# Handover from attention to experts: order of logits, weight transposes and slots, a normed copy on GpSimd, and unread fill products

## What was changed

- PE issues the logits chunk by chunk between the transposes of the last norm ahead of the experts (`norm_T(logits(l))`), and in layer 2 the attn_w products in the same way (`norm_T(attended)`). In both, one fill product follows each of the first three transposes of a chunk.
- Fill products are added: 8 ahead of the last projection of attention in layers 1 and 2, 14 behind it in all three, 14 between the two norms of layer 2.
- `hres` is written by GpSimd, 16 instructions from a wait on the second variance on; DVE writes `xh` alone. DVE waits for GpSimd by chunk (`h_ready`), takes `hres` statistics behind each chunk's add, and updates x behind the second norm instead of ahead of it.
- PE's transposes of attn_w and gate_w, and ACT's copies of them, come ahead of the first norm of that handover.
- ACT copies the first 8 groups of expert weights ahead of the route's exponential. PE's three parts are 0 to 8, 8 to 22 and 22 to 24.
- DVE computes the rows from the slots ahead of the first two stagings, and ahead of its waits for loaded and copied weights.
- Two semaphores are merged into others (`cap_waited` becomes `gp_waited`, `masked_bk_ready` becomes `bvs_ready`).

```diff
@@ GpSimd
+                if l == 2:
+                    g.wait_ge(sem("var_ready"), sq_before[plan.index(("both", "x"))] + 2)
+                    g.sem_inc(sem("gp_waited"), 1)
+                    for j in range(NT):
+                        g.tensor_scalar(hres[:, j, :], x[:, j, :], mv[:, j, 0:1], rstd[:, j:j + 1],
+                                        ALU.subtract, ALU.mult).then_inc(sem("h_ready"), 1)
@@ VectorE, normalise
-                    if kind == "both":
-                        own(v.tensor_scalar(outs[1][:, j, :], src[:, j, :], mv[:, j, 0:1], rstd[:, j:j + 1],
-                                            ALU.subtract, ALU.mult))
@@ VectorE, experts: the computation from slots_mm to slots_ready is moved up
-                v.wait_ge(sem("loaded_experts"), 16 * N_PAR[l])
                 if l == 1:
                     v.sem_inc(sem("y_taken"), 2)
+                v.wait_ge(sem("slots_mm"), l)
+                slot_token = slot_of[:, 0:nq]
...
+                v.sem_inc(sem("slots_ready"), 1)
+                v.wait_ge(sem("loaded_experts"), 16 * N_PAR[l])
                 if l == 2:
                     v.wait_ge(sem("wexpT_ready"), 3 * E)
                 stage(0, 0)
                 stage(0, 1)
@@ VectorE, layer 2 between attention and experts
-                    normalise(x, D, "both", [xh, hres], NT - 2)
+                    normalise(x, D, "both", [xh], NT - 2)
                     own.wait()
                     for c in range(NC):
+                        v.wait_ge(sem("h_ready"), 4 * c + 4)
                         v.wait_ge(sem("attw_mm"), c + 1)
                         own(v.tensor_tensor(hres[:, 4 * c:4 * c + 4, :], hres[:, 4 * c:4 * c + 4, :],
                                             ps[:, 4 + c % 2, :].rearrange("p (j d) -> p j d", d=D), ALU.add), "hres_ready")
-                    own.wait()
+                        own.wait()
+                        statistics(hres, range(4 * c, 4 * c + 4))
+                    normalise(hres, D, "one", [xh], NT)
                     own(v.scalar_tensor_tensor(x[:, :, :], hres[:, :, :], gates[:, 6:7], x[:, :, :], ALU.mult, ALU.add))
-                    normalise(hres, D, "one", [xh])
@@ ScalarE, experts
+                if l == 2:
+                    expert_weights(0, 8)
                 s.wait_ge(sem("route_sub"), l)
...
                 if l == 2:
+                    expert_weights(8, 24)
@@ TensorE
+                        if each and k < 3:
+                            dense(3, 1)
                     ins.then_inc(sem("norm_T"), 1)
+                    if each and c > 0:
+                        pe.wait_ge(sem("norm_feature"), feature + c)
+                        each(c - 1)
...
                     outputs_T(NG - 1)
+                    dense(3, 8)
...
+            def logits(l):
+                def chunk(c):
+                    for j in range(4 * c, 4 * c + 4):
+                        ins = pe.matmul(ps[:, 7, E * j:E * j + E], xnT[:, P * j:P * j + P], gw[l][:, :],
+                                        start=True, stop=True)
+                    if c == NC - 1:
+                        ins.then_inc(sem("logits"), 1)
+                return chunk
+            def attended(c):
+                if c == 0:
+                    pe.wait_ge(sem("prep2_ready"), 1)
+                if c >= 2:
+                    pe.wait_ge(sem("hres_ready"), c - 1)
...
-                    expert_weights_T(8, 16)
+                    expert_weights_T(8, 22)
...
-                    expert_weights_T(16, 24)
+                    expert_weights_T(22, 24)
...
-                norm_T()
                 if l == 2:
                     pe.transpose(ps[:, 7, 0:P], attw[:, :], ident[:, :])
                     pe.transpose(ps[:, 7, P:P + E], gwn[:, :], ident[0:E, 0:E]).then_inc(sem("prep2_T"), 1)
...
+                dense(3, 14)
+                if l == 2:
+                    norm_T(attended)
+                    dense(3, 14)
+                norm_T(logits(l))
                 experts(l)
```

More of the change, by code:

```diff
@@ L1512, in experts, with expert_weights @@
                 fetch_table(ACT.Exp)
+                def expert_weights(lo_n, hi_n):
+                    t = table(2)
+                    for n in range(lo_n, hi_n):
+                        s.wait_ge(sem("wexp_T"), n + 1)
+                        s.copy(t[:, n // 3, F * (n % 3):F * (n % 3) + F], ps[:, n % 4, :]).then_inc(sem("wexpT_ready"), 1)
+                if l == 2:
+                    expert_weights(0, 8)
                 s.wait_ge(sem("route_sub"), l)
@@ L1518, in experts @@
                 if l == 2:
-                    t = table(l)
-                    for n in range(3 * E):
-                        s.wait_ge(sem("wexp_T"), n + 1)
-                        s.copy(t[:, n // 3, F * (n % 3):F * (n % 3) + F], ps[:, n % 4, :]).then_inc(sem("wexpT_ready"), 1)
+                    expert_weights(8, 24)
                 fn = ACT.Gelu_apprx_tanh if l == 1 else ACT.Relu
@@ L2021, in attention @@
                 project_out(NG - 1)
+            def logits(l):
[11 more added lines that the diff above has]
+                    pe.wait_ge(sem("hres_ready"), c - 1)
+                for k in range(4):
+                    j = 4 * c + k
+                    ins = pe.matmul(ps[:, 4 + c % 2, P * k:P * k + P], xnT[:, P * j:P * j + P], attwT[:, :],
+                                    start=True, stop=True)
+                ins.then_inc(sem("attw_mm"), 1)
             def experts(l):
-                for j in range(NT):
-                    o = ps[:, 7, E * j:E * j + E]
-                    ins = pe.matmul(o, xnT[:, P * j:P * j + P], gw[l][:, :], start=True, stop=True)
-                ins.then_inc(sem("logits"), 1)
                 def expert_weights_T(lo_n, hi_n):
```

36 lines of the change are left out of this document (14 added, 22 removed).

## What the kernel has to compute

```python
x = x + tanh(g_xattn[l]) * xattn_l(layernorm(x), ctx)
x = x + tanh(g_ffn[l])   * ffn_l(layernorm(x))
```

```python
h = x + layer_norm(x, ln1) @ attn_w.T          # x is already layernorm'ed here
t = layer_norm(h, ln2)
logits = t @ gate_w.T                          # 2048 tokens x 8 experts
top_vals, top_idx = top_k(logits, 2); rw = softmax(top_vals)
out = h + sum over e of comb[:, e] * (silu(t @ gate_proj[e].T) * (t @ up_proj[e].T)) @ down_proj[e].T
```

## The kernel as it stood

| | |
|---|---|
| device time, three runs | 1149.81, 1155.42, 1155.87 us; median 1155.42 |
| the profiled execution | 1150.2 us, its span 1148.4 us, mean granted clock 0.817 |
| busy share of the span | PE 68%, DVE 61%, ACT 38%, POOL 24% |
| the chain that ended last, by engine | PE 48%, DVE 28%, POOL 7%, waiting for nothing shown 6%, ACT 5%, DMA 4% |
| the three handovers, attention to first gather | 358 to 390, 578 to 651, 987 to 1024 us |

### Profiler output for the unedited kernel

One profiled execution on the slowest core, in us unless ns is written; L12 is line 12 of the kernel. 1 busy time (PEld: TensorE's weight loads), 2 busy tenths in 40 slices (PEclk: granted clock), 3 DMA queues, 4 the chain that ended last, 5 costly groups with the idle time before them and its releaser, 6 DMA issues.

```text
span 1148.4 us, 22692 instructions
## 1 busy us (share of the span) xinstructions
PE 780.3 (68%) x8068; PEld 646.4 (56%) x8071; DVE 705.3 (61%) x1722; ACT 435.4 (38%) x969; POOL 271.2 (24%) x310
## 2 busy tenths in 40 slices
PE   0337418116997494789857499974899997639880
PEld 0216114015776394467737499973587776629780
DVE  5866886895574433668664455647767767353334
ACT  1433407431353263255523333322444444216550
POOL 1000000000000374065500277730000000027771
PEclk9658768557997598699965799996899999559995
DMA  7300000003301013600001011128000000101114
GB/s 198 107 1 1 1 0 1 0 0 101 66 0 38 18 52 114 180 1 0 1 1 37 14 48 49 46 61 203 2 1 0 0 0 1 37 14 52 50 53 122
DMA packets 72965, 48.05 MB, mean 42 GB/s; under 512 B 19546, under 2 KB 65637, under 8 KB 72901
## 3 DMA queue, kind: packets, MB, share of 16 engines
q1 hardware_dynamic: 64484, 31.80, 10.4%
q0 software_dynamic: 6464, 13.25, 3.7%
q10 hardware_dynamic: 1952, 2.15, 0.6%
HBM read 33.74 MB, written 13.43 MB: 41 GB/s over the span
## 4 chain that ended last, share of the span: by engine, by line
PE 48%; DVE 28%; POOL 7%; issue 6%; ACT 5%; DMA 4%; DVEq 0%; ACTq 0%; POOLq 0%; SPq 0%; another core or an unknown queue 0%
PE ps L2081 8%; PE ps L2095 4%; PE ps L1942 4%; POOL rows_y L545 4%; PE ps L1594 3%; PE ps L1606 3%; POOL arena L540 3%; PE ps L1882 3%; PE ps L1855 2%; PE ps L1895 2%; DMA rows_y<-arena,row_out 2%; PE ps L1838 2%; DVE bst L569 2%; DVE x L1214 2%; PE ps L2026 2%
## 5 line engine op out<-in xcount | busy, mean ns | idle before, releaser
L540 POOL DMA_INDIRECT arena<-rows_x,row_in x101 | 100.1, 991 | 240.5 <-DVEq L1200 210.7
L2081 PE MATMUL ps<-arena 128*128 128x128 f32 x1120 | 150.1, 285 | 0.7 <-ACT arena L1532 0.4
L2081 PEld LDWEIGHTS ps<-arena 128*128 128x128 f32 x1120 | 139.8, 200 | 2.0 <-issue 0.6
L2095 PE MATMUL ps<-arena 128*128 x808 | 111.1, 281 | 9.0 <-DVE arena L1163 8.7
L545 POOL DMA_INDIRECT rows_y<-arena,row_out x101 | 104.6, 1035 | 43.1 <-issue 20.2
L2095 PEld LDWEIGHTS ps<-arena 128*128 128x128 f32 x808 | 99.5, 194 | 14.5 <-issue 14.2
L1149 DVE COPY arena<-arena 128x644 f32 (+1 forms) x101 | 61.6, 610 | 70.7 <-DVE arena L1163 31.5
L1606 PE MATMUL ps<-ident,xh 128*128 128x128 f32 x128 | 37.2, 450 | 85.2 <-DVE xh L601 69.0
L881 DVE TENSOR_REDUCE arena<-ps 128x8 f32<-128x512 f32 (+1 forms) x96 | 57.3, 597 | 54.3 <-PE ps L1855 34.8
L1402 ACT COPY arena<-ps 128x512 f32<-128x512 f32 (+1 forms) x96 | 46.3, 515 | 110.4 <-PE ps L1882 110.4
L1543 ACT ACTIVATE arena<-ps,arena 128x128 f32<-128x128 f32 x248 | 70.7, 368 | 44.8 <-PE ps L2081 44.8
(11 more groups left out here) (296 smaller groups left out, 1599.1 us busy)
## 6 DMA issues: line engine op xcount, KB each, us to landing
arena<-rows_y SPq DMA_DIRECT2D x20, 256.0 KB, 4.7
arena<-in_L_ffn_w SPq DMA_DIRECT2D x2, 2048.0 KB, 9.1
arena<-in_L_ffn_w SPq DMA_DIRECT2D x16, 256.0 KB, 6.8
rows_x<-xh SPq DMA_DIRECT2D x3, 1024.0 KB, 5.1
rows_x<-zero SPq DMA_DIRECT2D x1, 2560.0 KB, 10.3
arena<-in_L_ffn_gate_proj SPq DMA_DIRECT2D x8, 256.0 KB, 5.0
arena<-in_L_ffn_up_proj SPq DMA_DIRECT2D x8, 256.0 KB, 5.0
arena<-in_L_ffn_down_proj SPq DMA_DIRECT2D x1, 2048.0 KB, 10.0
```

What stands on the lines that cost most here:

```text
L540: g.indirect_dma_start(xq[:, q % XS, :], None, rows_x, bass.IndirectOffsetOnAxis(row_in[:, q:q + 1], 0)).then_inc(sem(f"xq_loaded{q % XS}" ...
L2081: ins = pe.matmul(ps[:, 2 * m + s_ % 2, P * f:P * f + P], wst[:, s_ % 4, lo:lo + P], xqT[:, s_ % 2, :], start=True, stop=True)
L2095: ins = pe.matmul(ps[:, 4 + s_ % 2, 0:P], hT[:, s_ % 2, f, :], w2[:, P * f:P * f + P], start=(f == 0), stop=(f == NF - 1))
```

## Measured

Run time went down by 3.6%.

The changed kernel takes 1109.97 us, the median of four runs (1109.15 to 1115.55); the kernel before, run beside it, 1152.62 (1148.54 to 1155.87). The ratio is 0.9642, with a 95% interval of 0.9592 to 0.9692. The profiled execution took 1109.89 us with a span of 1108.1, against 1150.2 and 1148.4: 40.3 us less of span.

The account below looks back on a forecast made before the run. No single engine bounds the kernel; much time sits in handovers from attention to experts. Layer gains 6.1, 20.9 and 6.1, together 33.1, took 1150.2 to 1117.1 us; a third of the distance to the median gave 1119, range 1109 to 1133.

Parts of the forecast that it names:

- better than summed: Whole kernel: no contention, all warm, second layer at its upper bounds, 1106 to 1112 us; chance 0.05.
- Layers 1 and 3, logits: Layers 1 and 3: logits between transposes, 8.0 us from first normed tile instead of 12.44; gain 4.4 each at clock 1.00.
- the cold rival: Handovers: fill doesn't hold the clock, PE at 0.50; 16 us less gain, 1133 to 1135; chance 0.28 including half cold.
- Layer 2, the second copy: Layer 2: hres on GpSimd, interleaved attn_w products, chunked statistics and late x update start second norm 8.4 us sooner.
- that memset: Earlier GpSimd memset (0.56 us) among DVE's normed tiles; one tile took 0.65 us instead of 0.34, read as contention.
- Second norm and logits, layer 2: Layer 2: half of this stretch at clock 0.50, 9.6 us instead of 12.6; gain 3 (0 to 4.6).
- Logits to counts: Layer 2: earlier weight copies free PE, placement counts 7.5 us behind logits instead of 10.1; gain 2.6.
- Counts to gather: Layer 2: slots no longer behind the weight copies, so the first gather leaves sooner; gain 6.9 us.
- Terms put at zero: Prep copies ahead of the square root (0 to +0.5 us) and unread fill (-0.5 to +1.1 for each layer), taken as 0.
- GpSimd slow: Layer 2: GpSimd's copy slow or excluding DVE, 1121 to 1130 us; chance 0.09 together with edits without effect.
- Slower from 3.3 us a tile: Layer 2: GpSimd tiles from 3.3 us on take all gains and more, 1161 us and more; chance 0.02.
- Edits without effect: Layer 2: slots or weight copies bound by something unseen, only norm gain kept, 11 less, 1130 us; 0.09 with slow GpSimd.

Follow-up runs that it names:

- the two halves apart: Two kernels against the changed one: all added fill removed, 1121.47 us; fill kept but attn_w and gate products behind their whole norm, 1120.92 us.
- the old order of the weights: Changed kernel with no weight group copied by ScalarE ahead of the route and PE's transposes in parts of 8, 8 and 8: 1116.32 us.
- the kernel with the old tail: Changed kernel with layer 2's x update ahead of the second norm again and statistics of all sixteen tiles in one go: 1127.33 us.
- the kernel with fill alone: Changed kernel with the fill kept, but attn_w products and logits behind the whole norm as before: 1120.92 us.

## Looking back

### Why the prediction was right, and which terms were off

The measured 1110 us lies 1 us inside the stated range. It also lies where the prediction had put the case "better than summed", to which it gave a chance of 0.05. What the runs show is for the most part that case: little contention, the clock at 1.00 up to the logits in layers 1 and 3, and the step from logits to counts below its warm bound. So the mechanism was right in the main, and the sum was too small by 4.6 us in the handovers.

*Layers 1 and 3, logits.* Predicted 8.0 us from first normed tile to logits, measured 7.52 in both; gain 4.9 instead of 4.4. A middle chunk and its products take 362.78 - 361.17 = 1.61 us, not 1.85: fill products and transposes alternate 0.11 us apart, where the sum had 0.14 for each fill product from the earlier trace rows and 0.13 for a transpose. The mechanism stands by the two halves apart: fill 3.3 us, interleaving 1.6. The take that the clock holds in layer 3 was right. For layer 1 it was right in all profiles but one, and that one gave the cold rival's price: 12.71 us measured, 13.8 predicted. A middle chunk with its products took 371.47 - 368.38 = 3.09 us, not 3.35, and the first records still had the high clock.

*Layer 2, the second copy.* The sum, 8.4 us gained, was right (8.3), for the wrong reasons: two errors of opposite sign. GpSimd's tile was taken as 0.56 us and takes 0.79. The step that failed is the line through two rows of one operation and no per-partition scalar. It nearly holds for one operation (0.60), and the second operation with its per-partition scalar adds 0.19 us. So "hres is hidden there" was wrong: it was ready 12.7 us behind its start, and DVE waited 2.6 us. The other error is the contention: DVE's sixteen tiles were taken as 7.3 us and took 4.50, beside 4.19 without GpSimd. These 2.8 us, booked for a contention that hardly came, paid for the first error: that the two nearly cancel is luck. The row had been read too strongly, too. The norm around that memset took hardly longer than one alone (timeline of before; alone 4.20):

```profile
275.84 4.30 DVE L601 TENSOR_SCALAR xh<-x,mv,rstd 128x128 f32<-128x128 f32 x16
```

One tile shows 0.65 us, but the memset cost the sixteen only 0.1 us together. The Trainium skill (SBUF — State Buffer, Who interferes with whom) states that a DVE operation in a two-port mode and a GpSimd operation lock each other out for a whole instruction. The traces don't bear that out for this pair of operations: the copy took 4.50 us and not 9.6 to 13.1. Whether DVE's tiles ran in a two-port mode, no run here shows.

Also, the credit was spread otherwise. By the times in the sum 0.9 us came from the copy (589.4 against 590.25), 4.7 from the products that DVE no longer waits for, and 2.9 from the tail. By the runs 4.2 us are the order of the tail (x update behind the norm 2.35, the rest statistics that run in DVE's waits), and 4.1 are GpSimd's copy and the interleaved products as a pair, 0.9 of it by the clock. Either of the two would have done almost alone.

*Second norm and logits, layer 2.* Half of it at 0.50 was right, the stretches show it; predicted 9.6 us, measured 9.21.

*Logits to counts.* Predicted 7.5 us, between 6.1 and 9.3, measured 5.50: the term that was mis-sized by 2.0. (Its own parts add to 4.2 + 1.6 = 5.8 and 7.3 + 1.6 = 8.9.) PE was back at 1.00 when the transposes came, and they were done before DVE had made its choices: PE waited 0.73 us for these. So the sum had PE on the path where DVE was. The cause was named rightly: with the old order PE waits 3.28 us for ScalarE, and the counts come 9.64 us behind the logits, some 1.4 of it by the clock.

*Counts to gather.* Predicted a gain of 6.9, measured 7.4. Fourteen groups in the middle part were hidden, as said. The prediction had booked all of it on the slots, and against the old order of the weights that is right: with that order and the slots moved, the gather leaves 2.49 us behind expert_of. That undoing the move costs only 4.0 is because the new order of the weights, alone, shortens DVE's wait by 3.4. In layers 1 and 3 the slots gave 2.2 and 1.9 us instead of 1.7.

*Terms put at zero.* The prep copies: x to the first norm is 4.42 us, before 4.43. The statistics of layers 1 and 3: 3.06 and 3.09 behind x, before 3.05 and 3.08, so the fourteen fill products cost nothing. Eight fill products ahead of the projection: -0.4 in each of layers 1 and 2, near the bound of -0.5.

*The rivals.* Cold handovers exist, one in 24 of layers 1 and 3, in one of twelve kernels. The prediction had given 0.28 to a result that is cold or half cold. GpSimd slow: true in part (0.79), without its price. Slower from 3.3 us a tile: far off. Edits without effect: none of the large ones, though GpSimd's copy nearly is one. The 11 us which that rival is said to cost don't add up: without 2.6 and 6.9 it is 9.5. The distance of 9 us from the forecast's 1119 to the measured 1110 is 4.6 us more in the handovers, 2.6 in the code around them, and the 1.9 that were added for the spread.

### What to carry to other kernels

At a handover between engines, write down for each link who waits for whom, and move what nobody waits for yet (a residual update, staging) behind the instruction that the next engine needs, and what others will be held up by (weight copies) ahead of it: here the tail, the slots and the weight order, each undone alone, cost 4.2, 8.1 and 5.1 us. Two edits that shorten parallel branches into the same wait must be priced as a pair, since each may be worth next to nothing once the other is in. Fill products that keep TensorE's clock are worth it only where the others wait for TensorE and not it for them, and their effect is to be read from the granted clock of the stretch, in more than one run.

### What the runs showed of the hardware that was not expected

- Two engines on the same SBUF data. DVE's 128 x 128 f32 tensor_scalar beside a running GpSimd tensor_scalar: sixteen in 4.50 us, alone in 4.19. GpSimd's own tiles took up to 0.87 us in that time, 0.79 behind it. Beside GpSimd tiles of 0.60 us DVE's sixteen took 4.78, beside tiles of 0.65 they took 5.03.
- GpSimd's tensor_scalar of 128 x 128 f32 has a price that depends on its operands: 0.60 us (one operation, a per-partition scalar), 0.65 (two, constants), 0.79 (two, per-partition scalars).
- The granted clock isn't fixed by the program. The same instructions ran layer 1 at 1.00 from the transposes to the logits in after, and in the kernel with the old tail the clock fell to 0.50 at its first transposes; the two are 5.2 us apart. What differed ahead of it, the traces don't show, and it stays open.
- Gate products (weight loads with 8 columns) kept PE busy for 7.00 us at 0.50 before and never raised the clock. In layer 2 of the kernel with fill alone the clock fell from 1.00 to 0.50 right behind 3.71 us of them, while PE went on working. Between transposes and fill they ran at 1.00 in layers 1 and 3, and in layer 2 the clock rose from 0.50 to 1.00 within that mixture. In layer 1 of the kernel with the old tail it didn't rise within the same mixture, from 365 to the logits at 376.46.
